# Expert up projections: from fp32 weights as loaded to high and low fp32r parts split on chip

**Trace summary.** The page is one execution under the profiler, slowest core; times in us unless marked ns, Lnnn a source line. Parts: engine busy times, 40 slices in busy tenths (PEclk is TensorE's granted clock), DMA queues, the critical chain, the costliest instruction groups (busy, mean ns, idle before and its releaser), DMA issues. The chain is left out here.

```text
span 2645.1 us, 36661 instructions
## 1 busy us (share of the span) xinstructions
PE 2285.2 (86%) x12086; PEld 1782.1 (67%) x12102; DVE 1617.1 (61%) x3184; ACT 884.6 (33%) x1679; POOL 896.6 (34%) x1213
## 2 busy tenths in 40 slices
PE   6967898876688999999999999986979999994776
PEld 4645676765576888888888888875756666652444
DVE  4865999994553555555554555576933444435997
ACT  1112333332222333333232222321124444443776
POOL 2555999982270000000000000073553333312554
PEclk9988999996598999999999999997969999997999
DMA  2113000001024322333345454231000000001000
GB/s 56 61 39 159 0 0 0 0 0 42 17 104 156 145 101 104 139 112 146 128 171 188 160 191 162 99 100 41 0 2 2 2 1 1 1 2 54 20 20 23
DMA packets 58724, 181.82 MB, mean 69 GB/s; under 512 B 9038, under 2 KB 45967, under 8 KB 52128
## 3 DMA queue, kind: packets, MB, share of 16 engines
q1 hardware_dynamic: 41504, 153.61, 16.1%
q0 software_dynamic: 6272, 16.85, 2.0%
q10 hardware_dynamic: 10880, 10.49, 1.1%
HBM read 147.02 MB, written 33.64 MB: 68 GB/s over the span
## 5 line engine op out<-in xcount | busy, mean ns | idle before, releaser
L1223 PE MATMUL ex_ps_up<-ex_xT,ex_wt 128*128 128x256 f32 x2560 | 573.0, 380 | 11.8 <-DMA ex_b<-experts_b_dram 11.8
L1223 PEld LDWEIGHTS ex_ps_up<-ex_xT,ex_wt 128*128 128x128 f32 x2560 | 482.2, 190 | 82.8 <-issue 19.0
L1195 POOL DMA_INDIRECT ex_routed<-ys_dram,place x66 | 66.3, 1005 | 937.5 <-DMA ys_dram<-ex_yrow 917.7
L1311 DVE SCALAR_TENSOR_TENSOR ex_gl<-ex_ps_up,ex_wt,ex_x 128x256 f32<-128x256 f32 x320 | 140.1, 480 | 263.0 <-ACT ex_x L1264 263.0
L1223 PE MATMUL ex_ps_up<-ex_xT,shared_w 128*128 128x256 f32 x1088 | 247.0, 385 | 3.9 <-DVE ex_glc L1315 3.2
L1223 PEld LDWEIGHTS ex_ps_up<-ex_xT,shared_w 128*128 128x128 f32 x1088 | 208.7, 193 | 33.4 <-issue 4.3
L1264 ACT ACTIVATE ex_x<-ex_ps_up,ex_wt 128x256 f32<-128x256 f32 x320 | 134.1, 470 | 274.9 <-PE ex_ps_up L1223 274.9
L1269 ACT ACTIVATE ex_th<-ex_glc 128x256 f32<-128x256 f32 x228 | 95.0, 417 | 360.3 <-DVE ex_glc L1315 360.3
L1998 DVE TENSOR_REDUCE at_mx<-at_ps_s 128x2 f32<-128x516 f32 x128 | 88.8, 694 | 184.7 <-PE at_ps_s L1838 184.7
L579 PE MATMUL rec_ps_sk<-rec_T,rec_ident 128*128 128x256 f32 (+1 forms) x512 | 138.5, 432 | 67.9 <-DVE rec_T L716 67.7
L517 POOL TENSOR_TENSOR rec_nrm<-rec_ss,rec_half 128x65 f32<-128x65 f32 x16 | 172.6, 10790 | 17.8 <-DVE rec_ss L700 17.8
(11 more groups left out here) (293 smaller groups left out, 4372.5 us busy)
## 6 DMA issues: line engine op xcount, KB each, us to landing
ex_wt<-experts_dram SPq DMA_DIRECT2D x40, 2568.0 KB, 9.4
xs_dram<-rec_zero_rows SPq DMA_DIRECT2D x10, 1024.0 KB, 12.3
ex_xrow<-xs_dram SPq DMA_DIRECT2D x40, 256.0 KB, 3.0
ys_dram<-ex_yrow ACTq DMA_DIRECT2D x40, 256.0 KB, 3.0
ex_b<-experts_b_dram SPq DMA_DIRECT2D x41, 128.0 KB, 3.2
tok_xa<-tok_x_dram SPq DMA_DIRECT2D x16, 260.0 KB
tok_xr<-tok_xr_dram SPq DMA_DIRECT2D x16, 256.0 KB, 2.8
out_dram<-ff_res SPq DMA_DIRECT2D x32, 128.0 KB, 1.7
```

Of the source, the lines that this page charges most:

```text
L1223: last = nc.tensor.matmul(ps_up[h % 2][:, w, k, :], w13[t.w][:, c, w, k, h * P:(h + 1) * P], xT[t.b][:, c, :], start=c == 0, stop=c == 1)
L1311: last = nc.vector.scalar_tensor_tensor(gl[:, k, :], ps_up[h % 2][:, 0, k, :], b13[t.w][:, h, 0, k:k + 1], x3[:, k, :], ALU.add, ALU.mult)
```

**Starting point.**

| what | before |
|---|---|
| time, median of 3 runs | 2643.6 us (2643.0 to 2644.96) |
| the profiled execution | 2646.84 us, span 2645.1 us |
| mean granted TensorE clock | 0.935 |
| TensorE matmul busy, whole span | 2285.2 us (86%) |
| VectorE / ScalarE busy, whole span | 1617.1 us (61%) / 884.6 us (33%) |
| up projections, matmul busy | 573.0 us (routed) and 247.0 us (shared), mean of one record 380 and 385 ns |
| first and last up projection start | 718.1 us and 1801.7 us |
| VectorE's gate (line 1318), 228 of them | mean 426 ns; 110.0 us idle before them, until tanh |
| stretch 1080 to 1200 us: TensorE / VectorE / ScalarE busy | 118.22 / 63.17 / 37.55 us; 556 matmul records; granted clock 1.00 |

**Computes.**

```python
D, I, E, TOPK = 256, 512, 8, 2
def body(acc, p):
    ew1, eb1, ew3, eb3, ew2, eb2, ce = p
    h = swiglu((xt @ ew1 + eb1) * (xt @ ew3 + eb3))      # "up": 256 -> 2 x 512, twice
    return (acc + ce[:, None] * (h @ ew2 + eb2), None)   # "down": 512 -> 256
routed, _ = jax.lax.scan(body, zeros, (w1, b1, w3, b3, w2, b2, comb.T))
shared = swiglu((xt @ sw1 + sb1) * (xt @ sw3 + sb3)) @ sw2 + sb2
return (routed + shared).reshape(b, s, d)
```

**Patch.** The weights of the up projections are laid out by chunk and loaded in four quarters of 128x1024 into one staging area (the place of the shared expert's, which is split first). ScalarE copies a quarter into an fp32r tile (the high part), VectorE subtracts that from the staged quarter (the low part); the tokens are split in the same way. Each block is then three fp32r matmuls: high x high, high x low, low x high. One set of split weights serves all routed tiles, a second one the shared tiles. `yrow` has one buffer instead of two, and `gate` and `routed` take the place of other tiles. The down projection stays fp32.

```diff
+    def splits_beside(t, h, after):
+
+        own = [(t, 3)] if h == 0 and not t.shared else []
+        return own + [(after, part) for part in ((), (), (0,), (1, 2))[h] if after and not after.shared]
+
     CH = I // P
     W13 = 2 * 2 * 2 * I
+
+    def quarter(h):
+        return slice(h * W13 // CH, (h + 1) * W13 // CH)
+
...
+        staged = shared_w[:, 0:W13]
+        parts = [[m.sb(f"{part}{kind}", [P, W13], F32R) for kind in ("routed", "shared")] for part in ("high", "low")]
+        w13 = [[w[:, :].rearrange("p (h c w g i) -> p h c w g i", h=CH, c=2, w=2, g=2) for w in part]
+               for part in parts]
+        wt = [m.sb(f"wt{u}", [P, EXPERT_COLS - W13]) for u in range(2)] + [shared_w[:, W13:EXPERT_COLS]]
...
-        xT = [m.sb(f"xT{b}", [P, 2, MT]) for b in range(2)]
+        xT = [[m.sb(f"xT{part}{b}", [P, 2, MT], F32R) for b in range(2)] for part in ("high", "low")]
...
+        yrow = m.sb("yrow", [P, 2, D])
+        routed = xn[:, 0:2 * RING, :].rearrange("p (r k) d -> p r k d", k=2)
...
+                expert = args["experts"][bass.ds(e, 1)].rearrange("o p n -> (o p) n")
+                for h in range(CH):
+                    sp.wait_ge(low_done, CH * t.row + h + 1)
+                    sp.dma_start(staged[:, quarter(h)], expert[:, quarter(h)]).then_inc(staged_in[h], 16)
                 if not first:
                     sp.wait_ge(down_done, t.n - t.gap + 1)
-                sp.dma_start(wt[t.w][:, :], args["experts"][bass.ds(e, 1)].rearrange("o p n -> (o p) n"))\
-                    .then_inc(w_in[t.w], 16)
+                sp.dma_start(wt[t.w][:, :], expert[:, W13:EXPERT_COLS]).then_inc(w2_in[t.w], 16)
...
-            for b in range(2):
-                pool.wait_ge(y_out[b], 16 * (GROUPS + 1))
+            pool.wait_ge(x_taken, LEAD + MIXED)
+            pool.wait_ge(y_out, 16 * (ROUTED + 1))
...
             def up(t, h, first):
                 if h == 0:
-                    if not t.shared:
-                        pe.wait_ge(w_in[t.w], 32 * t.g + 32)
-                    pe.wait_ge(xT_copied, t.n + 1)
+                    pe.wait_ge(x_low, t.n + 1)
+                if not t.shared or first:
+                    pe.wait_ge(low_done, CH * t.split + h + 1)
                 if not first:
                     pe.wait_ge(half_gate, 4 * t.n + h - 1)
                 for w in range(2):
                     for k in range(2):
                         for c in range(2):
-                            last = nc.tensor.matmul(ps_up[h % 2][:, w, k, :],
-                                                    w13[t.w][:, c, w, k, h * P:(h + 1) * P], xT[t.b][:, c, :],
-                                                    start=c == 0, stop=c == 1)
+                            for part, x_part in ((0, 0), (0, 1), (1, 0)):
+                                last = nc.tensor.matmul(ps_up[h % 2][:, w, k, :], w13[part][t.kind][:, h, c, w, k, :],
+                                                        xT[x_part][t.b][:, c, :], start=c == 0 and part == x_part,
+                                                        stop=c == 1 and part == 1)
                 last.then_inc(up_done, 1)
...
+                nc.scalar.activation(xT[0][t.b][:, :, :], ps_xT[:, :, :], ACT.Copy).then_inc(x_high, 1)
+
+            def split(t, h):
+                if not t.shared:
+                    act.wait_ge(staged_in[h], 16 * t.row + 16)
+                nc.scalar.activation(parts[0][t.kind][:, quarter(h)], staged[:, quarter(h)], ACT.Copy)\
+                    .then_inc(high_done, 1)
+
+            def chunk(t, h, first, splits):
                 q = 4 * t.n + h
+                if h == 0 and not t.shared:
+                    act.wait_ge(w2_in[t.w], 32 * t.g + 32)
                 act.wait_ge(up_done, q + 1)
                 if not first:
                     act.wait_ge(half_gate, q)
@@ -1264,14 +1293,16 @@
                     last = nc.scalar.activation(x3[:, k, :], ps_up[h % 2][:, 1, k, :], ACT.Identity,
                                                 bias=b13[t.w][:, h, 1, k:k + 1])
                 last.then_inc(x3_done, 1)
+                for of, part in splits:
+                    split(of, part)
 
                 act.wait_ge(half_gate, q + 1)
                 nc.scalar.activation(th[:, :], glc[:, 0, :], ACT.Tanh, scale=1.702).then_inc(th_done, 1)
 
...
-            def chunk(t, h):
+            def split(t, h):
+                dve.wait_ge(high_done, CH * t.split + h + 1)
+                nc.vector.tensor_tensor(parts[1][t.kind][:, quarter(h)], staged[:, quarter(h)],
+                                        parts[0][t.kind][:, quarter(h)].bitcast(F32), ALU.subtract)\
+                    .then_inc(low_done, 1)
+
+            def split_x(t):
+                dve.wait_ge(x_high, t.n + 1)
+                nc.vector.tensor_tensor(xT[1][t.b][:, :, :], ps_xT[:, :, :], xT[0][t.b][:, :, :].bitcast(F32),
+                                        ALU.subtract).then_inc(x_low, 1)
+
+            def chunk(t, h, splits):
                 q = 4 * t.n + h
                 head_steps.round(q)
                 tail_steps.round(q)
@@ -1314,17 +1357,19 @@
                 nc.vector.tensor_scalar(glc[:, 0, :], gl[:, 0, :], 7.0, 0.5, ALU.min, ALU.mult)
                 nc.vector.tensor_scalar(glc[:, 1, :], gl[:, 1, :], -7.0, 7.0, ALU.max, ALU.min)\
                     .then_inc(half_gate, 1)
+                for of, part in splits:
+                    split(of, part)
                 dve.wait_ge(th_done, q + 1)
-                tail_steps.then_wait(nc.vector.scalar_tensor_tensor(gate[:, :], th[:, :], 1.0, glc[:, 0, :],
+                tail_steps.then_wait(nc.vector.scalar_tensor_tensor(th[:, :], th[:, :], 1.0, glc[:, 0, :],
                                                                     ALU.add, ALU.mult))
-                nc.vector.scalar_tensor_tensor(hT[t.b][:, h, :], glc[:, 1, :], 1.0, gate[:, :],
+                nc.vector.scalar_tensor_tensor(hT[t.b][:, h, :], glc[:, 1, :], 1.0, th[:, :],
                                                ALU.add, ALU.mult).then_inc(h_done, 1)
 
...
+                    dve.wait_ge(y_out, 16 * t.row + 16)
+                    nc.vector.tensor_tensor(yrow[:, :, :], ps_y[:, :, :], over(b2[t.w][:, :], 1, 2), ALU.add)\
...
-                    chunk(t, h)
+                    if h == 2 and after:
+                        split_x(after)
+                    chunk(t, h, splits_beside(t, h, after))
...
@@ -2525,6 +2575,7 @@
     w13 = np.stack([up(a["L0_ffn_w1"], a["L0_ffn_sw1"]), up(a["L0_ffn_w3"], a["L0_ffn_sw3"])], axis=3)
     w2 = np.concatenate([a["L0_ffn_w2"], a["L0_ffn_sw2"][None]]).reshape(E + 1, I // P, P, D).transpose(0, 2, 1, 3)
     b13 = np.stack([bias(a["L0_ffn_b1"], a["L0_ffn_sb1"]), bias(a["L0_ffn_b3"], a["L0_ffn_sb3"])], axis=3)
+    w13 = w13.reshape(E + 1, P, 2, 2, 2, I // P, P).transpose(0, 1, 5, 2, 3, 4, 6)
```

More of the change, by code:

```diff
@@ L1044, in __init__ @@
         self.w = 2 if self.shared else u
+        self.kind = int(self.shared)
         self.row = None if self.shared else 2 * g + u
+        self.split = 0 if self.shared else self.row + 1
 def experts(nc, H, xn, xs, ys, place, share, whose, shared_w, args):
@@ L1104, in experts @@
         ident = m.sb("ident", [P, P])
[L1105 to L1108, removed]
+        staged = shared_w[:, 0:W13]
[3 more added lines that the diff above has]
+        wt = [m.sb(f"wt{u}", [P, EXPERT_COLS - W13]) for u in range(2)] + [shared_w[:, W13:EXPERT_COLS]]
+        w2 = [w[:, 0:CH * D].rearrange("p (h d) -> p h d", h=CH) for w in wt]
+        b13 = [w[:, CH * D:EXPERT_COLS - W13].rearrange("p (h w g) -> p h w g", h=CH, w=2) for w in wt]
         b2 = [m.sb(f"b2{u}", [P, D]) for u in range(3)]
         xrow = [m.sb(f"xrow{b}", [P, 2, D]) for b in range(2)]
-        xT = [m.sb(f"xT{b}", [P, 2, MT]) for b in range(2)]
+        xT = [[m.sb(f"xT{part}{b}", [P, 2, MT], F32R) for b in range(2)] for part in ("high", "low")]
         x3 = m.sb("x3", [P, 2, MT])
@@ L1115, in experts @@
         th = m.sb("th", [P, MT])
-        gate = m.sb("gate", [P, MT])
         hT = [m.sb(f"hT{b}", [P, CH, MT]) for b in range(2)]
-        yrow = [m.sb(f"yrow{b}", [P, 2, D]) for b in range(2)]
-        routed = m.sb("routed", [P, RING, 2, D])
+        yrow = m.sb("yrow", [P, 2, D])
+        routed = xn[:, 0:2 * RING, :].rearrange("p (r k) d -> p r k d", k=2)
         ps_xT = m.ps("ps_xT", [P, 2, MT])
@@ L1127, in experts @@
         shared_b2_in = m.sem("shared_b2_in")
-        w_in = [m.sem(f"w_in{u}") for u in range(2)]
+        staged_in = [m.sem(f"staged_in{h}") for h in range(CH)]
+        w2_in = [m.sem(f"w2_in{u}") for u in range(2)]
+        high_done = m.sem("high_done")
+        low_done = m.sem("low_done")
         x_in = [m.sem(f"x_in{b}") for b in range(2)]
@@ L1131, in experts @@
         xT_done = m.sem("xT_done")
-        xT_copied = m.sem("xT_copied")
+        x_high = m.sem("x_high")
+        x_low = m.sem("x_low")
         up_done = m.sem("up_done")
```

(28 more changed lines are left out.)

**Predicted.** TensorE was taken as nearly full, with a loop through VectorE just beneath that would set the tile after the change. Loop +56, other tiles -10, starting splits +4, slower fp32r +15: about +65 us, so 2710 us, range 2640 to 2810.

**After the run.** New time over old: 1.0275, so slower.

| | before | after |
|---|---|---|
| time, median | 2643.38 us (2643.0 to 2644.96, 4 runs) | 2715.91 us (2712.99 to 2720.49, 4 runs) |
| ratio to before, 95% interval | 1 | 1.0275 [1.0257, 1.0293]: slower |
| span of the profiled execution, mean granted clock | 2645.1 us, 0.935 | 2715.1 us, 0.917 |
| first up projection to last down projection | 718.1 to 1815.3 us | 720.5 to 1884.5 us |
| VectorE / ScalarE busy, whole span | 1617.1 / 884.6 us | 1815.9 / 1035.8 us |

A tile's time is the distance between the starts of two down projections in the trace; a plain tile is a routed tile with no shared one next to it. The time at half clock is worked out from the granted clock. The expert stage is 66.8 us longer, nearly the whole difference; the stages behind it are as they were. Busy time alone would not have told this: TensorE's fell from 2285.2 to 2211.2 us.

The account below looks back on a forecast made before the run.

Parts of the forecast that it names:

- A loop just under TensorE's limit: Expert stage: down projection, up chunk 1, VectorE's chunks 1 to 3, next down; 19.5 us a tile against 18.1 before.
- The rise over before: Whole kernel: the longer loop in forty tiles, less a gain elsewhere, plus two additions, makes about +65 us.
- a gain on the shared ones: Seventeen tiles without a routed successor come to 17.1 us, about -10 us because other adds hold the last ones.
- 4 us for starting splits: Splitting weights at the start of the expert stage adds 4 us.
- 15 us for slower fp32r: Up projections: fp32r matmuls somewhat slower than attention's row of two in 0.22 us add 15 us.
- full granted clock after the change: Expert stage: TensorE read at full granted clock before, 118.2 of 120 us busy; no clock loss in the sum.
- The splits might hide in VectorE's waits: Expert stage, strongest way to the other side: tiles at VectorE's own 15.8 us, about 2550 us; faster had chance 0.14.
- fp32r with full weight loads at 0.2 us: Up projections, far side: fp32r at 0.2 us gives near 2870 us; no separate chance, slower overall 0.81.

**Why the time and the direction were right, and one term of the sum was missing.**

The kernel became 72.5 us slower (2643.4 to 2715.9). The main cause is VectorE's subtraction for the low parts of the next tile's weights, 1.22 us per quarter, in the one chain that sets a tile's length: down projection, up chunk 1, VectorE's chunks 1 to 3, next down projection. With seven eighths of that subtraction left out and everything else in place the kernel took 2607.4 us, less than before the change. It costs in two ways. With unread matmuls in TensorE's waits, so that its clock stayed at full speed, the kernel took 2670.8 us: 26 us over the kernel before beside it are the longer chain, the splits at the stage's start included, and 45.1 us are TensorE at half clock behind the waits that the chain gives it.

- *A loop just under TensorE's limit sets the tile after the change.* Right. A tile at full clock took 19.12 us against 19.5 predicted. The terms, with what was predicted in brackets: from the start of the down projection to VectorE's first instruction of chunk 1 (gl) 7.47 us (7.12), of which the down projection 3.36 (3.56), up chunk 1 3.04 (2.64, with matmuls 0.11 us apart and not 0.12) and the end of up with ScalarE's copy x3 1.07 (0.92); VectorE's chunk 1 2.70 (2.76); the copy of y and the tokens' low part 1.20 (1.36); chunk 2 3.24 (3.50); chunk 3 4.51 (4.72). A fourth subtraction put into the chain made the tile 20.3 us and the kernel 2761.1 us, with the same work on VectorE; so the place of the subtraction, and not VectorE's amount of work, decides.
- *The rise over before.* Forty tiles by 19.5 minus 18.1 us, less a gain on the shared ones, plus 4 us for starting splits and 15 us for slower fp32r, gave 65 us. Over-sized for the chain: it gave about 26 us. A tile before took 18.27 to 18.53 us, not 18.1 (a count of records over time ran a little short, and plain tiles, the routed ones with no shared tile next to them, waited up to 1.1 us for an expert's load); the chain came out 0.35 us shorter; and with its matmuls 0.12 us apart already in that, the 15 us for slower fp32r did not come on top.
- *The step that failed: full granted clock after the change.* The prediction read 1.00 in the stretch before and carried it over without saying so: its sum has no term for the clock. In a stretch of 292.7 us within the stage TensorE's busy time fell from 283.5 to 245.7 us, by two waits per tile of 1.34 and 2.06 us, and the mean granted clock there fell to 0.94. The down projection behind a wait, which the change does not touch, then took 5.4 us instead of 3.7, inside the chain; 16 of 22 plain tiles paid 1.7 us so. The 45 us missing and the 39 us too many (65 less 26) nearly cancelled, so a forecast of 2710 us was close for a reason that is half wrong. The Trainium skill, "TensorE: Matmul & The Clock Gate", section "HAM oscillation — how this bites in real kernels", describes a kernel whose tiles each start at the lower clock because TensorE waits for a transfer between them. The trace agrees in part: the stage had 162.5 us at half clock against 45.3, but 6 of the 22 plain tiles had none, after waits of the same length.
- *The splits might hide in VectorE's waits, tiles of 15.8 us.* They could not: VectorE's large wait (4.18 us in a tile) lies ahead of chunk 1, and only one of four subtractions, the tile's own last one, stands there.
- *fp32r with full weight loads at 0.2 us.* It did not come: 0.12 us, with each weight load under the matmul before it.

Moving the first split out of the chain shows how the two terms trade: alone it changed nothing (2721.9 us), because TensorE's two waits merged into one of 3.05 us and every plain tile then fell to half clock; with that wait filled it took 2658.9 us, 11.9 us less than with both waits filled and the split left in its place.

**What to carry to other kernels.**

When a change takes work off a full engine and hands it to others, write down the loop through all engines that closes once per tile, and price what is added inside it and outside it separately; a full engine may hide a second limit close beneath it (here a wait of 0.28 us at the down projection was a sign of it). If the result leaves TensorE waiting where it used to be full, add a term for its clock: the instructions behind the wait can cost nearly half as much again (here 5.4 us against 3.7), and unread matmuls in the wait are a cheap test of that. A single change inside such a loop can look neutral because it trades one term for the other, so look at full-clock and half-clock tiles separately. How many tiles are hit cannot be read from the length of the waits alone, as the first point below shows.

**What the runs showed of the hardware that was not expected.**

- In a tile of about 20 us, two waits of TensorE of 1.34 and 2.06 us, with a chunk of 24 matmuls between them, came with half clock in 16 of 22 plain tiles, and one wait of 3.05 us with half clock in 22 of 22. With one more subtraction put into the chain the waits were 1.34 and 3.2 us, longer in all, and yet only 9 of 22 plain tiles were lengthened by half clock. The waits of up to 1.4 us that were left when seven eighths of the subtraction were left out brought none. What decides is open.
- GpSimd's subtraction of two SBUF tiles (2.41 us) held VectorE's instructions that read only SBUF and started beside it to 2.0 to 2.44 us, also the clip with its one input (0.28 us alone); VectorE's gl, which has an input in PSUM, took 0.47 us beside it and 0.47 us alone.
